# Expert tiles of a mixture layer handled in pairs, in a fused decoder layer on 8 cores

### What is the reference?

```python
shared_act = silu(einsum('bsh,hd->bsd', x, shared_gate))
shared_out = einsum('bsd,dh->bsh', shared_act * (x @ shared_up), shared_down)
router_probs = softmax(einsum('bsh,he->bse', x, router), axis=-1)
topk_probs, topk_idx = top_k(router_probs, 2)
coef = sum(one_hot(topk_idx, 8) * topk_probs[..., None], axis=2)
gate = einsum('th,ehd->etd', x_flat, experts_gate)
up   = einsum('th,ehd->etd', x_flat, experts_up)
expert_out = einsum('etd,edh->eth', silu(gate) * up, experts_down)
routed = einsum('eth,te->th', expert_out, coef)
x = x + routed + shared_out
```

### Which lines change?

The tiles go in pairs. The two gate products of a pair fill one bank (2 x 256 columns), the two up products another; tanh, `gated`, `hidden`, scale and both splits each work on 512 columns; the down product still goes by tiles. `hidden` has four slots and is scaled in place. TensorE waits for `gated` of the pair before ahead of a new gate product and for `hidden` of the pair before ahead of a new up product. The turned coefficients go through the down bank. For the last block some small router buffers lie in finished stages' buffers. All five orders are new; SYNC's letters are as many as before.

```diff
+PAIRS = TILES // 2
 def ffn_chain(z):
     steps = [(z, kind, 0) for kind in (
-        "moments", "rstd", "normalise", "norm_turn", "norm_hi", "norm_lo", "router", "gate", "rank", "router_exp",
-        "up", "tanh", "product", "choose", "coef_turn", "coef_copy", "coef_spread")]
-    for n in range(TILES):
-        more = n + 1 < TILES
-        if n >= SHARED_TILES:
-            steps.append((z, "scale", n))
-        steps += [(z, "gate", n + 1)] * more + [(z, "split_hi", n), (z, "split_lo", n)]
-        steps += [(z, "up", n + 1), (z, "tanh", n + 1), (z, "product", n + 1)] * more
-        steps += [(z, "down", n)]
+        "moments", "rstd", "normalise", "norm_turn", "norm_hi", "norm_lo", "router", "rank", "router_exp")]
+    steps += [(z, "gate", 0), (z, "gate", 1), (z, "up", 0), (z, "tanh", 0), (z, "up", 1), (z, "product", 0)]
+    steps += [(z, kind, 0) for kind in ("choose", "coef_turn", "coef_copy", "coef_spread")]
+    for pair in range(PAIRS):
+        if pair:
+            steps.append((z, "scale", pair))
+        steps += [(z, "split_hi", pair), (z, "split_lo", pair)]
+        if pair + 1 < PAIRS:
+            n = 2 * (pair + 1)
+            steps += [(z, "gate", n), (z, "gate", n + 1), (z, "up", n), (z, "tanh", pair + 1), (z, "up", n + 1),
+                      (z, "product", pair + 1)]
+        steps += [(z, "down", 2 * pair), (z, "down", 2 * pair + 1)]
     return steps + [(z, "result", 0), (z, "store", 0)]
...
-                    nc.scalar.activation(f.tanh_sb[:, :], f.gate_up_bank[n % 2][:, 0:T], ACT.Tanh,
+                    nc.scalar.activation(f.tanh_sb, f.gate_bank[:, :], ACT.Tanh,
                                          scale=0.5 / WS).then_inc(f.tanh_done.sem, 1)
...
+                    nc.vector.scalar_tensor_tensor(out=f.gated, in0=f.tanh_sb, scalar=1.0, in1=f.gate_bank[:, :],
+                                                   op0=ALU.add, op1=ALU.mult).then_inc(f.gated_done.sem, 1)
                     dve.wait_ge(f.gated_done.sem, f.gated_done.at(fb, n + 1))
...
+                    dve.wait_ge(f.up_done.sem, f.up_done.at(fb, n + 1))
+                    if f.hidden_lo_done.begun(fb, n - 1):
+                        dve.wait_ge(f.hidden_lo_done.sem, f.hidden_lo_done.at(fb, n - 1))
+                    hidden = f.hidden[:, 2 * (n % 2):2 * (n % 2) + 2, :].rearrange("p n t -> p (n t)")
+                    nc.vector.scalar_tensor_tensor(out=hidden, in0=f.up_bank[:, :], scalar=0.5 / WS, in1=f.gated,
+                                                   op0=ALU.mult, op1=ALU.mult).then_inc(f.hidden_done.sem, 1)
...
                 if kind in ("gate", "up"):
+                    pair = n // 2
                     if kind == "gate":
                         if n == 0:
                             pe.wait_ge(xT_lo_done[z].sem, xT_lo_done[z].at(fb))
-                        if n == 1:
-                            pe.wait_ge(f.coef_copied.sem, f.coef_copied.at(fb))
-                        if f.hidden_done.begun(fb, n - 1):
-                            pe.wait_ge(f.hidden_done.sem, f.hidden_done.at(fb, n - 1))
-                    half = int(kind == "up")
+                        if n % 2 == 0 and f.gated_done.begun(fb, pair):
+                            pe.wait_ge(f.gated_done.sem, f.gated_done.at(fb, pair))
+                        bank, done = f.gate_bank, f.gate_done
+                    else:
+                        if n == 0:
+                            pe.wait_ge(f.choose_steps.sem, f.choose_steps.at(fb, 1))
+                        if n % 2 == 0 and f.hidden_done.begun(fb, pair):
+                            pe.wait_ge(f.hidden_done.sem, f.hidden_done.at(fb, pair))
+                        bank, done = f.up_bank, f.up_done
...
-                    last = split_product(f.gate_up_bank[n % 2][:, half * T:(half + 1) * T],
+                    last = split_product(bank[:, (n % 2) * T:(n % 2 + 1) * T],
                                          [(w(name, kt, c, P), (xT_hi[z][:, kt, :], xT_lo[z][:, kt, :]))
                                           for kt in range(KT)])
-                    if kind == "up":
-                        last.then_inc(f.gate_up_done.sem, 1)
+                    if n % 2:
+                        last.then_inc(done.sem, 1)
                 if kind == "coef_turn":
...
-                    nc.tensor.transpose(f.gate_up_bank[1][0:NSEQ * EXPERTS, 0:SEQ],
+                    if f.result_done.begun(fb - 1):
+                        pe.wait_ge(f.result_done.sem, f.result_done.at(fb - 1))
...
+                    nc.tensor.transpose(f.down_bank[0:NSEQ * EXPERTS, 0:SEQ],
...
                 if kind == "down":
...
-                    pe.wait_ge(f.hidden_lo_done.sem, f.hidden_lo_done.at(fb, n + 1))
+                        pe.wait_ge(f.coef_copied.sem, f.coef_copied.at(fb))
+                    pe.wait_ge(f.hidden_lo_done.sem, f.hidden_lo_done.at(fb, n // 2 + 1))
```

More of the change, by code:

```diff
@@ L254 @@
-    TENSOR: (
[L255 to L262, removed]
+        "WWIWWKZIWIWIIIKIKUWIVUVUIWVUIVKIWVUUWIVIUKVXWVIIVXUIUVWUIUAVWBUIAVBAWABBAISTBWTIABXTSXSTFKFFSTFFSDTF"
@@ new lines @@
+        "TICTSTSFFTDSSDDITDTISCFTFSCTCTDCSFKSIICSTXFSXDTCFKSTTTIFKCTSSDSSFTFDSCDIFCDFDSTIDCFTCSTSFCITFIXFSTXF"
+        "SCTKDFTFSTFTICTSFSKSIDSIFFCDSDCDFTCSFDFTDTCSTICISXFTDCFSXTFSTFTKSTTFFIFDTCDSDTDSDFSITFFSDISCFCTSCFTF"
+        "KCSTIICXFTSDFXSTSCTFTFSTFFKFTCSSTDSTSKFCTSCFFCSCSFFFTSTCXTSDFDFSXDCFFDTDTFFSDTTFCSTSFSSKTFFDSCCDSCFD"
+        "CDCFDXFDXCFFDFFFFCFCDCCDCDDCDFCDFFDFFGFGGFGFGGFFGFGFGGFGGG"),
+    VECTOR: (
+        "IWIWIWIIWIIIIWWIIKIUIVIUWIVIVUIUKVWIKIWIUIVUIVKUVIXUVXIVXIVUWIUVIXUWIWIABIUABVUAIBVUAWBVIWXIATXBWATB"
+        "SAXBFSTFXSFTFTKFFSSDKDCDCDDCICCFIIITIFTTITSTSFTISTXSTXSISXDCFXSDSCIKCDFFCKCDCFICDFCDIDDTFTFFISTISITF"
+        "ITSSXTDSXFTXTCISXFCSISKCFCDKCCDDCICFFDFIDFIDDIFITFFSISTTSTXFTDXSCTXSTTFDCSIXSCSIKCFDDCDKCDFIDDCCIFTF"
+        "TFTIFIFFFTISISTDSXTFXSTTXCDSXSFCDSSFCCDCDCFDCCDDTKFFTFTFTFSFSFKSTXSXTFTXTSCSFCXCSFSDFCDCDCDCCFFDFDTF"
+        "DDFKTSFFTSSKXXCXFXCDFDCCCFCDCCDFDDDDFFFFCFCDFDFCDGGGGFGGFGFGFGGFG"),
@@ new lines @@
+    TENSOR: (
+        "IIMIIIIKIMIUVIKUUIVUVIVVUUUIVVUKVUIVIUVIUKVUUIVIVUVVXUVVIXVUUVIUVUIUVIBAUAUABIBVAUABBVUAABBIAVABIBAT"
+        "ABTSXBABTSXSFTKFFFFTFDSKFFSFDCFDCDFCFDTCITFCTFSFTSITDSFIDSTFFDFIDTSTTFCFSFCTSIFSTCDCTFFISCFSFDXTSFCF"
+        "XSDFCTFKSDTCFFTCKTCDICTCFDIDFCSDFSTISDFFSTFCDSDTSCFFDFSFDFIDCTFDFCITFSSFFTCFISCTFDFXFFFTXSFFFTSCKCTF"
+        "FFSFCKTCDTICFDCFFFTDCISFDSITDFSFDSFICFSDFTCDISDFFCSFDFSTITFDCFDTFCSFCXTDFSFTCXFTFFSFFTCSFTKFSTDCTKCD"
+        "FFDFFCDIFFCFDFIDTFFTCDSDTDSITDFSDFFFTSFFISCDSFCIFSFCTSCFFITFCSFTXDCFTFXSFFTSFDTCSFFTCFFSFTCFDFCFDFCF"
+        "DFCKFTDCFTSFFTDSKSSTFCTSFFCFSFCFSCTSFSFFFCTFFFXTFCSFTFDFSDCXDFFSFFDFCFDTFFTSFFDFFDTCFTCDDCFCFFDCTSKD"
+        "STFSDTSFFCFDSFSFCTSDKFCDSFCFDCDFCXFDCXFFDFFFDFFFCFCFFCFDCFFCFFDCFFDDFDFCDCFFCDDCDCDFCDFFCFDFFDCDFFFF"
+        "GFFGFGGGGFFFFGGGGGFFFFFFGGFGGFFGFGGFGGGFGGGGGGGGFFFFGGGG"),
@@ L422, in __init__ @@
                 name = tag[z]
[L423 to L434, removed]
+                spent = rotary_parts[:, :, :, :].rearrange("p a b t -> p (a b t)")
+                self.taken = 0
@@ new lines, in own @@
+                def own(label, shape, dt=F32):
+                    if z == FFN:
+                        return sb(f"{label}_{name}", shape, dt)
+                    n = int(np.prod(shape[1:])) * (1 if dt == F32 else 0.5)
+                    at, self.taken = self.taken, self.taken + int(n)
+                    tile = spent[:, at:at + int(n)] if dt == F32 else spent[:, at:at + int(n)].bitcast(dt)
+                    names = "abc"[:len(shape) - 1]
+                    return tile.rearrange(f"p ({' '.join(names)}) -> p {' '.join(names)}",
+                                          **dict(zip(names[1:], shape[2:]))) if len(names) > 1 else tile
@@ new lines, in __init__ @@
+                self.logits = own("logits", [P, NSEQ, EXPERTS])
+                self.top_logit = own("top_logit", [P, NSEQ])
+                self.shifted_logits = own("shifted_logits", [P, NSEQ, EXPERTS])
+                self.exps = own("exps", [P, NSEQ, EXPERTS])
+                self.exp_sum = own("exp_sum", [P, NSEQ])
+                self.exp_inv = own("exp_inv", [P, NSEQ])
+                self.router_probs = own("router_probs", [P, NSEQ, EXPERTS])
+                self.greater = own("greater", [P, NSEQ, EXPERTS, EXPERTS], BF16)
@@ L435, in __init__ @@
+                self.equal = own("equal", [P, NSEQ, EXPERTS, EXPERTS], BF16)
+                self.rank = own("rank", [P, NSEQ, EXPERTS])
+                self.coef = own("coef", [P, EXPERTS, NSEQ])
+                self.coefT = (sb(f"coefT_{name}", [NSEQ * EXPERTS, SEQ], F32) if z == FFN
+                              else latT[0:NSEQ * EXPERTS, 0:SEQ])
                 if z == FFN:
                     self.coef_rows, self.result = coef_rows, result
-                    self.hidden_c = sb("hidden_c", [P, 2, T], F32)
@@ L438, in __init__ @@
[L438 to L442, removed]
```

(70 more changed lines are left out.)

38 lines of the change are left out of this document (10 added, 28 removed).

### Where does the old version spend its time?

One profiled execution on the slowest core, in us unless ns is written; L12 is line 12 of the kernel. 1 busy time (PEld: TensorE's weight loads), 2 busy tenths in 40 slices (PEclk: granted clock), 3 DMA queues, 4 the chain that ended last, 5 costly groups with the idle time before them and its releaser, 6 DMA issues.

```text
span 470.1 us, 12746 instructions; the slowest of 8 cores (463.6 to 470.1 us)
## 1 busy us (share of the span) xinstructions
PE 415.2 (88%) x4902; PEld 347.1 (74%) x4902; DVE 354.7 (75%) x979; ACT 252.4 (54%) x569; POOL 230.7 (49%) x308
## 2 busy tenths in 40 slices
PE   6669878977999989999999989997899998879995
PEld 6558677755878867887788777885788777657884
DVE  3667899999678899888988898688667676576433
ACT  2535646663587367636854567546564642533432
POOL 3746656322665553656357524752364334412665
PEclk9788989999999999999999999999999999999999
DMA  7656235410521233121313005221510040002201
GB/s 195 168 146 188 69 98 128 139 46 26 178 80 35 64 95 117 32 81 55 114 64 92 26 2 126 63 65 47 148 36 4 25 134 25 3 24 91 90 3 46
DMA packets 43849, 37.20 MB, mean 79 GB/s; under 512 B 5644, under 2 KB 40844, under 8 KB 42764
## 3 DMA queue, kind: packets, MB, share of 16 engines
q1 hardware_dynamic: 43788, 36.38, 27.0%
HBM read 21.38 MB, written 2.16 MB: 50 GB/s over the span
## 4 chain that ended last, share of the span: by engine, by line
PE 39%; DVE 29%; POOL 9%; issue 8%; ACT 7%; DMA 3%; SPq 3%; POOLq 0%; DVEq 0%; ACTq 0%
PE gate_up_bank L1264 11%; PE down_bank L1264 7%; PE score_bank L1441 5%; PE setup_bank L1264 5%; DVE top_score L1163 4%; POOL hidden_c L814 3%; PE out_bank L1470 3%; DVE gated L1230 2%; POOL hidden_lo L819 2%; SPq L657 2%; ACT probs L936 2%; PE out_bank L1264 2%; DMA ctxT_in<-in_ctxT 2%; PE out_bank L1478 2%; DVE hidden L1240 1%
## 5 line engine op out<-in xcount | busy, mean ns | idle before, releaser
L819 POOL TENSOR_TENSOR hidden_lo<-hidden_c,hidden_hi 128x256 f16<-128x256 f32 x70 | 46.9, 671 | 69.7 <-ACT hidden_hi L971 69.6
L1163 DVE TENSOR_REDUCE top_score<-score_bank 128x4 f32<-128x512 f32 x102 | 68.6, 685 | 11.4 <-PE score_bank L1441 10.9
L1264 PE MATMUL gate_up_bank<-xT_hi_ffn,wide_hi 128*128 128x256 f16 x280 | 77.0, 275 | 0.0
L1264 PE MATMUL gate_up_bank<-xT_hi_ffn,wide_lo 128*128 128x256 f16 x280 | 76.8, 274 | 0.0
L1264 PE MATMUL gate_up_bank<-xT_lo_ffn,wide_hi 128*128 128x256 f16 x280 | 76.8, 274 | 0.0
L814 POOL TENSOR_TENSOR hidden_c<-hidden,coef_rows 128x256 f32<-128x256 f32 x56 | 40.7, 726 | 54.9 <-DVE hidden L1240 48.3
L936 ACT ACTIVATE probs<-score_bank 128x512 f32<-128x512 f32 x102 | 59.6, 598 | 14.5 <-PE score_bank L1441 14.0
L971 ACT CAST hidden_hi<-hidden_c 128x256 f16<-128x256 f32 x70 | 28.3, 404 | 55.4 <-POOL hidden_c L814 52.2
L1230 DVE SCALAR_TENSOR_TENSOR gated<-tanh_sb,gate_up_bank 128x256 f32<-128x256 f32 x70 | 29.2, 417 | 29.7 <-ACT tanh_sb L957 29.4
L786 POOL TENSOR_SCALAR_AFFINE_SELECT probs<-probs 128x512 f32<-128x512 f32 x64 | 40.3, 644 | 13.9 <-ACT probs L936 13.7
L957 ACT ACTIVATE tanh_sb<-gate_up_bank 128x256 f32<-128x256 f32 x70 | 26.8, 382 | 21.1 <-PE gate_up_bank L1264 20.2
(11 more groups left out here) (289 smaller groups left out, 1224.3 us busy)
## 6 DMA issues: line engine op xcount, KB each, us to landing
coef_rows<-coef_scratch_ffn SPq DMA_DIRECT2D x7, 1024.0 KB, 5.3
x_in<-in_x SPq DMA_DIRECT2D x8, 256.0 KB, 3.4
ctxT_in<-in_ctxT SPq DMA_DIRECT2D x16, 128.0 KB, 3.3
x_again<-in_x SPq DMA_DIRECT2D x8, 256.0 KB, 3.0
q_packed_selfo<-self_qk_hi SPq DMA_DIRECT2D x64, 32.0 KB
k_packed_selfo<-self_qk_hi SPq DMA_DIRECT2D x32, 64.0 KB, 2.4
k_packed_crosso<-cross_qk_hi SPq DMA_DIRECT2D x32, 64.0 KB, 3.1
q_packed_crosso<-cross_qk_hi SPq DMA_DIRECT2D x32, 64.0 KB, 2.4
```

The source lines that it names most:

```text
L819: nc.gpsimd.tensor_tensor(f.hidden_lo[:, n % 2, :], f.hidden_c[:, n % 2, :], f.hidden_hi[:, n % 2, :], ALU.subtract).then_inc(f.hidden_lo_ ...
L1163: nc.vector.reduce_max((top_prompt if b in PROMPT[z] else top_score)[s][:, heads:heads + HG], bank[:, :].rearrange("p (h k) -> p h k", h=H ...
L1264: last = mm(dst, a, b, start=(n == 1 and not opened), stop=(closes and n == 3 * len(pairs)), skip_group_check=True)
```

### How long did it take before?

| | before |
|---|---|
| time, median of 3 runs | 471.68 us (471.22 to 474.87) |
| span of the profiled execution, slowest core (7) | 470.1 us; all cores 463.6 to 470.1 |
| TensorE busy | 415.2 us (88%), 4902 matmuls |
| VectorE busy | 354.7 us (75%), 979 instructions |
| ScalarE busy | 252.4 us (54%), 569 instructions |
| GpSimd busy | 230.7 us (49%), 308 instructions |
| mean granted TensorE clock, core 7 | 0.977 |

### Faster or slower?

Change in run time: -4.7%.

| | before | after |
|---|---|---|
| time, median | 473.0 us (471.22 to 474.87, 4 runs) | 450.69 us (449.65 to 450.93, 4 runs) |
| ratio | | 0.953, 95% interval 0.950 to 0.956 |
| span of the profiled execution, slowest core | 470.1 us | 449.2 us |
| mean granted clock, median of the two dies | 0.984, 0.985 | 0.979, 0.978 |

The account below looks back on a forecast made before the run. The prediction took TensorE as nearly full (48.67 of 50 us busy) in a mixed chain, 39% TensorE. Savings of 4.6 + 2.2 + 1.4 = 8.2 us less 2.8 gave 5.4 us saved: 466 us, range 457 to 475.

Parts of the forecast that it names:

- TensorE's work is unchanged, so only waits can be saved: Matmuls keep number and size; only the other three engines' part of the chain and TensorE's waits for them can shrink.
- Shorter elementwise steps less the cost of granularity, 8.2 - 2.8 = 5.4 us: Steps on 512 columns take 8.2 us off the chain; coarser work at the end adds 2.8; net 5.4 us saved.
- Half as many handoffs: Fewer handoffs between engines, by pair instead of tile, may save a little; left out of the sum.
- Granularity adds 2.8 us at the end: Nothing hides the last tiles: a pair's six elementwise steps add 2.1 us, the first down product about 0.7.
- each kind of product now has one bank, so TensorE waits: Rival: TensorE waits for the preceding pair's read, 0.3 us per pair, 12 us in all, giving 478; slower by over 1%: 0.17.
- Price by the share of the chain (29% VectorE, 7% ScalarE): Each engine's percentage saving applied to its chain time: VectorE 4.6, ScalarE 2.2, GpSimd 1.4 us, together 8.2.

### Why was the prediction wrong?

The main cause of the measured outcome, first: with gate and up products in separate banks, tanh waits for the gate products only, so it no longer holds up the other stages' work behind it in ScalarE's fixed order, and the new order relies on that. With the old shared banks put back in the new order, at tile-wide steps, the kernel took 474.6 instead of 454.1 us: 20.5 us, nearly the whole gain of 22 (the four moves in the order that this run needs cost 2.2 us by themselves, 452.9 against 450.7). With that one wait alone made stricter (tanh after both up products of its pair too) it took 483.3 us against 452.9 in the same order without it: 30.4 us. That wait is longer than the one of the kernel before, which was for one tile's two products, so the 30.4 us are the wait's price in the new order and not a share of the gain.

What the order adds is not shown as well. With pairs and separate banks, but all other stages in before's order, the kernel took 483.8 us; its feed-forward steps were placed by a search, and a search of that kind over the whole order made both kernels some 22 us slower (495.5 and 473.0 us, still 22.5 us apart). So in the orders tried, neither the banks nor the order gained alone (483.8 and 474.6 us against 473 before), and both together gave 450.7. The parts don't add up to 22 us, and no share is claimed for each; a better order for the old banks is not excluded.

- **TensorE's work is unchanged, so only waits can be saved: right but for the start.** Every matmul of the layer stayed. 76 warm-up matmuls went (84 before, 8 after, all in the first 32 us, 13.0 us of busy time before), and the last step of the first feed-forward norm started only 1.3 us sooner. From 100 to 350 us the count of matmuls rose from 2857 to 2968.
- **Shorter elementwise steps less the cost of granularity, 8.2 - 2.8 = 5.4 us: right in kind, somewhat too high.** The kernel with everything new except that the steps are 256 columns wide and handed on by the tile took 454.1 us, so the wide steps in pairs are worth 3.4 us net. The durations came within 7% of the estimates (680 ns for 685, 618 for 598, 1156 for 1238). The Trainium skill, "Perfetto Trace Analysis", Optimizing Scalar/DVE Operations, says that every instruction pays a fixed access cost and that grouping can help where the engine is saturated. The trace agrees on the first (417 ns twice against 680 once).
- **Half as many handoffs, "may add a little, which I leave out": no gain is seen.** At 256 columns, handing on by the pair costs 4.2 us against handing on by the tile (458.3 and 454.1 us).
- **Granularity adds 2.8 us at the end: missed.** From the last block's norm to its result the time fell from 38.5 to 35.3 us. It is also 35.3 us with narrow steps handed on by the tile, so wide steps in pairs added nothing there; narrow steps handed on by the pair took 37.6. Each of these is one profiled run.
- **The step that failed: the sum took its terms from durations alone, and read the new banks only as a risk** ("each kind of product now has one bank, so TensorE waits"). That risk was small: after the change TensorE's weight loads into these banks wait 0.2 us for `gated` and no counted time for `hidden`, and with the gate product made to wait for `hidden` again the kernel took 452.5 us against 450.7. What the banks give was never priced. It was 20.5 us in the new order (474.6 against 454.1 us), and everything new but the wide steps, banks and order above all, gave 18.9 of the 22 us (473.0 against 454.1 us). The line in the diff was `gate_up_done` turned into `gate_done` in front of tanh. The waits of before pointed there: VectorE 29.4 us for tanh and ScalarE 20.2 us for the products, 8.4 and 6.4 us after. They are no price, as the kernel in before's order had only 7.2 us of that ScalarE wait and took 483.8 us.
- **Price by the share of the chain (29% VectorE, 7% ScalarE): too narrow.** ScalarE is 54% busy and 7% of the chain, and yet the one wait in its queue moved 30 us. The shares tell what a faster instruction saves, not what an unblocked queue does.

The Trainium skill, "PSUM — Partial Sum Buffer", Summary: rules for kernel authors, says to read PSUM beside a running matmul from a different bank (or at least a different quadrant), with semaphores by bank. By that rule the shared bank is what made tanh wait for the up products. No run here shows two engines in one bank; what the trace shows is the price of waiting, 52.0 us of ScalarE against 5.4.

Four things stay open. The coefficients' transpose went to the down bank, and TensorE's wait for it fell from 3.9 to 0.4 us; that was not tried alone. Of 21 warm turns only 2 are left, which was not tried alone either; the kernel with the old banks had only 2 as well and took 474.6 us, so that alone isn't the gain. `hidden` got four slots and is scaled in place; no run took that back. And GpSimd now waits 18.1 us for the coefficients' transfer, which is 3% of the chain; what that costs was not tried.

### What carries over to other kernels?

When a diff splits one PSUM bank by consumer, look up what the first reader now waits for, and what stands behind it in its engine's order: an engine that is half idle can still hold up the rest while it waits at the head of its queue. A change of buffers and a change of order belong together: price and test them as one, since neither alone was faster here, in the orders tried, than where it started. Where a sum of durations gives 1%, look in the table of waits for rows of 20 us and more at the lines that the diff touches before the range is set. Such a row says where to look and not how much comes off.

### What did the hardware show that was not expected?

- GpSimd's float32 subtraction of 512 columns with a float16 outcome took 1156 ns for `hidden_lo`, where the same form for `self_qk_lo` took 1238 ns in the kernel before and 1270 ns in the kernel after; halves of `hidden_lo` took 672 ns each.
- A single stricter wait in front of tanh lengthened the kernel by 30 us with no change in any instruction. It is met 40 times; for the tiles of blocks 0 to 6 the trace counts 25 waits with 52.0 us in all, 2.1 us each: TensorE's busy share fell from 88 to 84%, at mean granted clocks of 0.974 and 0.968 on the slowest cores of the two profiled runs.
